# Local attention layers that average the inputs and apply a folded value-output weight

### Which function is being tuned?

```python
def shift_tokens(t):
    a, s = jnp.split(t, 2, -1)
    s = jnp.pad(s, ((0, 0), (1, 0), (0, 0)))[:, :-1]
    return jnp.concatenate([a, s], -1)

def attn_layer(x, Wqkv, qs, ksc, Wo):
    q, k, v = jnp.split(x @ Wqkv, 3, -1)
    ...                                   # l2norm, scales, rotary on q and k
    # local_attention: each window of 32 queries sees the 64 keys of its own
    # window and of the one before it
    sim = jnp.einsum('bhwie,bhwje->bhwij', bq, bk2) * QK_SCALE
    attn = jax.nn.softmax(jnp.where(mask, -jnp.finfo(sim.dtype).max, sim), -1)
    out = jnp.einsum('bhwij,bhwje->bhwie', attn, bv2)
    ...
    return out @ Wo

for i in range(DEPTH):                    # DEPTH = 6
    x = attn_layer(shift_tokens(x), Wqkv[i], q_scale[i], k_scale[i], Wo[i]) + x
    x = ffn_layer(shift_tokens(x), ln_g[i], ln_b[i], W1[i], b1[i], W2[i], b2[i]) + x
```

### Which lines change?

Each head's output times its output weight is a sum over keys of the attention weight times (input times value weight times output weight). The change uses this: it never makes the values.

- Once a layer, `wv0` and `wv1` multiply value weight and output weight of each head into one 128x128 matrix per head (`WVO`).
- Once a sequence, 22 DMAs (`xd`) put the shifted inputs into window order (`XW`); the eight DMAs a tile for the values, the piece `v` and its copy are gone.
- `u0` and `u1` replace `o`: each multiplies the 64 inputs of a window pair, as a 64x128 stationary operand, with the softmax weights of eight heads at once.
- `wo` has sixteen products (one a head, contraction over 128 features) instead of eight (two heads each).
- ScalarE's `uT0`, `uT1` replace `vn` and `oT`.
- The planned times of all pieces are other ones; the two halves of the scores, `s0` and `s1`, now stand next to each other. There are three buffers `XS` instead of four.

```diff
-            if piece == "v":
-                p = claim("v", n)
-                pe.matmul(p[:, 0:512], xs, wqkv[:, 2048:2560], start=True, stop=True)
-                pe.matmul(p[:, 512:1024], xs, wqkv[:, 2560:3072], start=True, stop=True).then_inc(*S.v_ps.up())
-            if piece == "o":
...
-                for e in range(4):
-                    for blk in range(4):
-                        for c in (2 * e, 2 * e + 1):
-                            for u in range(2):
...
-                                i = pe.matmul(p[64 * (c % 2):64 * (c % 2) + 64, 512 * u + 128 * e + 32 * blk:512 * u + 128 * e + 32 * blk + 32],
-                                              v, pT[half, q0:q0 + 32], start=True, stop=True, skip_group_check=True)
+            if piece in ("u0", "u1"):
+                g = int(piece[1])
+                pe.wait_ge(*S.PT.at(n + 1))
+                pe.wait_ge(*xw[m % 2].at(352 * (m // 2 + 1)))
...
+                for blk in range(2):
+                    for u in range(2):
+                        half = slice(64 * u, 64 * u + 64)
+                        i = pe.matmul(p[:, 512 * u:512 * u + 512].rearrange("p (c b q) -> p c b q", c=8, b=2)[:, :, blk, :],
+                                      w[half, k % 2, 2 * g + blk, :], pT[half, g, :, blk, :], start=True, stop=True,
+                                      skip_group_check=True)
             if piece == "wo":
-                for c in range(8):
-                    i = pe.matmul(p[:, 0:128], o[:, c, :], wo[:, c, :], start=(c == 0), stop=(c == 7))
+                for u in range(2):
+                    for c in range(8):
+                        i = pe.matmul(p[:, 0:128], o[:, u, c, :], w[:, u, c, :], start=(u == c == 0), stop=(u == 1 and c == 7))
+        def fold(piece, l):
...
+            for c in range(4):
+                for u in range(2):
+                    i = pe.matmul(p[:, 512 * u + 128 * c:512 * u + 128 * c + 128], wvT[half, 4 * g + c, :], wo[half, 4 * g + c, :],
+                                  start=True, stop=True, skip_group_check=True)
-            if piece == "vn":
-                act.activation(VN[n % 3], ps("v", n), ACT.Copy).then_inc(*S.vn.up())
-            if piece == "oT":
-                act.activation(OT[n % 2], ps("o", n).rearrange("p (c q) -> p c q", c=8), ACT.Copy).then_inc(*S.oT.up())
+            if piece in ("uT0", "uT1"):
+                act.activation(UT[n % 2][:, :, :, 64 * g:64 * g + 64],
+                               ps(f"u{g}", n).rearrange("p (u c q) -> p u c q", u=2, c=8), ACT.Copy).then_inc(*uT[g].up())
-    TILE = {"q1": 999, "q0": 1401, "sq1": 1620, "ro1": 1906, "ro0": 1925, "sq0": 1965, "ssum": 2373, "radd1": 2611,
-            "radd0": 2660, "rt": 2714, "halo": 3047, "nrm1": 3153, "t1": 3243, "nrm0": 3267, "kT": 3653, "t0": 3679,
-            "qT": 4344, "v": 4525, "s0": 4629, "s1": 5135, "vn": 5275, "vd": 5578, "mx": 5817, "ex": 6084,
-            "sum": 6578, "pn": 6759, "p": 6942, "PT": 7468, "o": 7478, "oT": 8280, "wo": 9611, "xxa": 10157}
+    TILE = {"radd1": 527, "radd0": 612, "q1": 781, "sq1": 1048, "q0": 1107, "ro1": 1109, "nrm0": 1119, "sq0": 1405,
+            "ro0": 1597, "nrm1": 1619, "ssum": 1634, "halo": 1942, "rt": 2157, "t1": 3368, "kT": 3549, "t0": 4299,
+            "qT": 4510, "s0": 4686, "s1": 4687, "mx": 4966, "pn": 5400, "ex": 5798, "sum": 6386, "p": 6680,
+            "PT": 6774, "u1": 7512, "u0": 7609, "uT1": 7666, "uT0": 7750, "wo": 8266, "xxa": 8426}
-    BATCH = {"sh": 0, "xs": 598, ... "fo": 26001, "xxf": 26619}
+    BATCH = {"xs": 0, "sh": 78, "xd": 4612, ... "fo": 23219, "xxf": 23497}
```

More of the change, by code:

```diff
@@ L47 @@
     "cbo": ((1, 128), F32),
-    "dWqkv": ((DEPTH, 128, 3072), F32),
+    "dWqk": ((DEPTH, 128, 2048), F32),
+    "dWvT": ((DEPTH, 128, 8, 128), F32),
     "dsc": ((DEPTH, 4, 64), F32),
@@ L1191, in phase_d @@
     XR, XX, ident, identb, maskd, mhalf = K.XR, K.XX, K.ident, K.identb, K.maskd, K.mhalf
-    L, wqkv, wo, w1, w2, b1, ln, rope, scb = W.L, W.wqkv, W.wo, W.w1, W.w2, W.b1, W.ln, W.rope, W.scb
+    L, wqk, wvT, wo, w1, w2, b1, ln, rope, scb = W.L, W.wqk, W.wvT, W.wo, W.w1, W.w2, W.b1, W.ln, W.rope, W.scb
     C.fence()
@@ L1195, in phase_d @@
     S = C.signals(
-        "step_dve step_pool sh_ps q_ps k_ps qt_ps kt_ps s_ps p_ps v_ps o_ps wo_ps ft_ps fg_ps fa_ps fo_ps",
-        "xs sq_q sq_k rt qT kT ex PT vn oT fn fzT fge en",
+        "step_dve step_pool sh_ps q_ps k_ps qt_ps kt_ps s_ps p_ps u0_ps u1_ps wo_ps wv0_ps wv1_ps ft_ps fg_ps fa_ps fo_ps",
+        "xs sq_q sq_k rt qT kT ex PT uT0 uT1 we0 we1 fn fzT fge en",
         "ro_q ro_k ssum sub rc xxa fone fstat fgm xxf estat xe",
         "radd_q radd_k nrm_q nrm_k halo pn frs tab ers zeroed",
-        "v0 v1 fs0 fs1 fs2 stored")
+        "xw0 xw1 fs0 fs1 fs2 stored")
     qk_ps, sq, ro, radd, nrm, t_ps = ((S.q_ps, S.k_ps), (S.sq_q, S.sq_k), (S.ro_q, S.ro_k), (S.radd_q, S.radd_k),
                                       (S.nrm_q, S.nrm_k), (S.qt_ps, S.kt_ps))
-    ld_qk, s_v = (L.ld_q, L.ld_k), (S.v0, S.v1)
+    ld_qk, u_ps, uT = (L.ld_q, L.ld_k), (S.u0_ps, S.u1_ps), (S.uT0, S.uT1)
+    wv_ps, we, xw = (S.wv0_ps, S.wv1_ps), (S.we0, S.we1), (S.xw0, S.xw1)
     tabs = [sb([128, 2, 4, 64]) for _ in range(2)]
     st2, nb2 = [stats(C) for _ in range(4)], [sb([128, 2]) for _ in range(4)]
-    NXS, NKT, NF, NT = 4, 3, 3, 2 * NB
+    NXS, NKT, NF, NT = 3, 3, 3, 2 * NB
     XS = [sb([128, 32 + 256]) for _ in range(NXS)]
@@ L1213, in phase_d @@
     PP = [sb([128, 16, 64]) for _ in range(3)]
-    VN = [sb([128, 1024]) for _ in range(3)]
-    VW = [sb([128, 3, 512]) for _ in range(2)]
+    XW = [sb([128, 2, 4, 128]) for _ in range(2)]
+    WVO = [sb([128, 2, 8, 128]) for _ in range(2)]
     PT = [sb([128, 1024]) for _ in range(2)]
-    OT = [sb([128, 8, 128]) for _ in range(2)]
+    UT = [sb([128, 2, 8, 128]) for _ in range(2)]
     SM = [sb([128, 3, 16]) for _ in range(3)]
     FB = [(stats(C), sb([128, 2]), sb([128, 2, 128]), sb([128, 2, 128]), sb([128, 3, 256])) for _ in range(NF)]
-    TILE = {"q1": 999, "q0": 1401, "sq1": 1620, "ro1": 1906, "ro0": 1925, "sq0": 1965, "ssum": 2373, "radd1": 2611,
[3 rows of a table removed]
[L1225 to L1228, removed]
+    TILE = {"radd1": 527, "radd0": 612, "q1": 781, "sq1": 1048, "q0": 1107, "ro1": 1109, "nrm0": 1119, "sq0": 1405,
[3 rows of a table added]
+    BATCH = {"xs": 0, "sh": 78, "xd": 4612, "fd": 9481, "frs": 12427, "fst": 12598, "fn": 15381, "fzT": 16086,
+             "ft": 16162, "fg": 18233, "fge": 18353, "fa": 18897, "fgm": 19057, "fo": 23219, "xxf": 23497}
+    LAYER = {"tab": 16000, "lvo": 8000, "wv0": 15677, "wv1": 15678, "we0": 15771, "we1": 15772,
+             "lqk": 32207, "lln": 46136, "lw1": 48997, "lb1": 49107, "lw2": 53419}
+    EDGE = {"e0": 25397, "e1": 26497, "e2": 28397, "e3": 28447, "out": 30797}
     order = [(1000 * (NT * l + k) + t, piece, l, k) for piece, t in TILE.items() for l in range(depth) for k in range(NT)]
@@ L1231, in phase_d @@
     order += [(1000 * NT * l + t, piece, l + 1, 0) for piece, t in LAYER.items() for l in range(depth - 1)]
+    order += [(-4000 + n, piece, 0, 0) for n, piece in enumerate(("wv0", "wv1", "we0", "we1"))]
     end0 = 1000 * NT * (depth - 1)
@@ L1235, in phase_d @@
     order = [x[1:] for x in sorted(order)]
-    freed = {"sh": S.xs, "q0": S.ro_q, "q1": S.ro_k, "t0": S.qT, "t1": S.kT, "s0": S.sub, "p": S.PT, "v": S.vn, "o": S.oT,
-             "wo": S.xxa, "ft": S.fzT, "fg": S.fge, "fa": S.fgm, "fo": S.xxf}
-    frees = {"sh": "xs", "q0": "ro0", "q1": "ro1", "t0": "qT", "t1": "kT", "s0": "mx", "p": "PT", "v": "vn", "o": "oT",
+    freed = {"sh": S.xs, "q0": S.ro_q, "q1": S.ro_k, "t0": S.qT, "t1": S.kT, "s0": S.sub, "p": S.PT, "u0": S.uT0, "u1": S.uT1,
+             "wv0": S.we0, "wv1": S.we1, "wo": S.xxa, "ft": S.fzT, "fg": S.fge, "fa": S.fgm, "fo": S.xxf}
+    frees = {"sh": "xs", "q0": "ro0", "q1": "ro1", "t0": "qT", "t1": "kT", "s0": "mx", "p": "PT", "u0": "uT0", "u1": "uT1",
              "wo": "xxa", "ft": "fzT", "fg": "fge", "fa": "fgm", "fo": "xxf"}
@@ L1246, in phase_d @@
             bufs.take((piece, l * NB + k), 1000 * (l * NT + 2 * k) + BATCH[frees[piece]])
+        if piece in ("wv0", "wv1"):
+            bufs.take((piece, l), 1000 * NT * (l - 1) + LAYER["we" + piece[2]] if l else -1000)
     def ps(what, n):
@@ L1265, in tile @@
                     pe.wait_ge(*ld_qk[g].at(16 * l + 16))
-                p, w = claim(piece, n), wqkv[:, 1024 * g:1024 * g + 1024]
+                p, w = claim(piece, n), wqk[:, 1024 * g:1024 * g + 1024]
                 pe.matmul(p[:, 0:512], xs, w[:, 0:512], start=True, stop=True)
@@ L1334, in tile @@
-            if piece == "wo":
[L1335 to L1338, removed]
-                for c in range(8):
-                    i = pe.matmul(p[:, 0:128], o[:, c, :], wo[:, c, :], start=(c == 0), stop=(c == 7))
-                i.then_inc(*S.wo_ps.up())
+            if piece in ("u0", "u1"):
+                g = int(piece[1])
```

(113 more changed lines are left out.)

11 lines of the change are left out of this document (removed).

### What does the profiler show before the change?

The page is one execution under the profiler, slowest core; times in us unless marked ns, Lnnn a source line. Parts: engine busy times, 40 slices in busy tenths (PEclk is TensorE's granted clock), DMA queues, the critical chain, the costliest instruction groups (busy, mean ns, idle before and its releaser), DMA issues.

```text
span 4454.2 us, 182201 instructions
## 1 busy us (share of the span) xinstructions
PE 3995.9 (90%) x79168; PEld 2929.8 (66%) x79168; DVE 3362.1 (75%) x6090; ACT 3370.5 (76%) x5129; POOL 2877.6 (65%) x2623
## 2 busy tenths in 40 slices
PE   7888456666887999999999999999999999999998
PEld 5666345455664667777777767777777767777777
DVE  4665898983555878787888877787888877887875
ACT  4665788884454878888888888887888888888886
POOL 1111788882435877776777777777777777777774
PEclk9999787878998999999999999999999999999999
DMA  2000000000000222222222222222222222222222
GB/s 63 2 2 2 1 1 1 1 1 28 2 2 8 61 66 57 70 64 56 64 67 66 62 61 59 71 62 57 62 59 73 63 58 60 70 66 56 62 56 64
DMA packets 173226, 201.21 MB, mean 45 GB/s; under 512 B 82256, under 2 KB 93712, under 8 KB 172304
## 3 DMA queue, kind: packets, MB, share of 16 engines
q1 hardware_dynamic: 172432, 189.56, 16.8%
HBM read 23.79 MB, written 2.10 MB: 6 GB/s over the span
## 4 chain that ended last, share of the span: by engine, by line
PE 72%; issue 8%; DVE 7%; POOL 6%; ACT 5%; DMA 0%; POOLq 0%; DVEq 0%; ACTq 0%; SPq 0%
PE ps L1331 8%; PE ps L1267 8%; PE ps L1340 7%; PE ps L1268 7%; PE ps L1297 6%; PE ps L1276 5%; PE ps L1315 4%; PE ps L1316 3%; PE ps L1370 3%; PE ps L1364 3%; PE ps L1381 3%; PE ps L1308 2%; DVE arena L616 2%; PE ps L362 2%; PE ps L1287 1%
## 5 line engine op out<-in xcount | busy, mean ns | idle before, releaser
L1605 POOL TENSOR_TENSOR arena<-arena 128x1024 f32<-128x1024 f32 x384 | 722.9, 1904 | 346.9 <-ACT arena L1415 346.9
L1599 POOL TENSOR_TENSOR arena<-arena 128x1024 f32<-128x1024 f32 x384 | 902.1, 2371 | 7.2 <-DVE arena L1507 7.2
L1506 DVE TENSOR_TENSOR arena<-ps,arena 128x1024 f32<-128x1024 f32 x384 | 466.7, 1215 | 189.4 <-ACT arena L1399 183.1
L1618 POOL TENSOR_TENSOR arena<-arena 128x1024 f32<-128x1024 f32 x192 | 365.5, 1904 | 310.3 <-DVE arena L1535 310.3
L1331 PEld LDWEIGHTS ps<-arena 64*64 64x64 f32 x24576 | 381.3, 135 | 166.4 <-issue 165.8
L226 POOL TENSOR_SCALAR arena<-arena 128x2 f32<-128x2 f32 x256 | 73.9, 288 | 611.7 <-DVE arena L220 600.6
L1507 DVE TENSOR_TENSOR arena<-ps,arena 128x1024 f32<-128x1024 f32 x384 | 465.8, 1213 | 0.0
L1515 DVE TENSOR_REDUCE arena<-arena 128x32 f32<-128x2048 f32 x192 | 437.8, 2280 | 0.7 <-issue 0.7
L1267 PE MATMUL ps<-arena 128*128 128x512 f32 x768 | 427.8, 639 | 5.6 <-DVE arena L1507 2.8
L1340 PEld LDWEIGHTS ps<-arena 128*128 128x128 f32 x3072 | 373.0, 192 | 90.4 <-issue 90.1
L1331 PE MATMUL ps<-arena 64*64 64x32 f32 x24576 | 406.1, 220 | 19.9 <-issue 18.9
(11 more groups left out here) (252 smaller groups left out, 9460.6 us busy)
## 6 DMA issues: line engine op xcount, KB each, us to landing
arena<-arena SPq DMA_DIRECT2D x768, 128.0 KB
arena<-arena SPq DMA_DIRECT2D x864, 64.0 KB
arena<-in_dWqkv SPq DMA_DIRECT2D x18, 512.0 KB, 4.9
arena<-arena SPq DMA_DIRECT2D x96, 63.5 KB
arena<-in_dWo SPq DMA_DIRECT2D x6, 512.0 KB
arena<-in_x SPq DMA_DIRECT2D x4, 512.0 KB, 7.5
out<-arena SPq DMA_DIRECT2D x8, 256.0 KB, 2.3
arena<-in_dW SPq DMA_DIRECT2D x6, 341.0 KB, 2.9
```

The lines of the kernel that those rows point to most:

```text
L1506: dve.tensor_tensor(o1, p.rearrange("p (h e) -> p h e", h=16), bc(cs, 1, 16), ALU.mult)
L1599: pool.tensor_tensor(a1[:, half], a1[:, half], T2[:, half], ALU.add).then_inc(*radd[g].up())
L1605: pool.tensor_tensor(a3, a3, bc(ss[:, 16 * g:16 * g + 16], 2, 64), ALU.mult).then_inc(*nrm[g].up())
```

### How long did it take before?

| what | value |
|---|---|
| time, median of 3 runs | 4451.77 us |
| the profiled execution: its time / its span | 4455.55 us / 4454.2 us |
| TensorE matmul busy | 3995.9 us (90%), 79168 instructions |
| TensorE weight load busy | 2929.8 us (66%) |
| VectorE busy | 3362.1 us (75%) |
| ScalarE busy | 3370.5 us (76%) |
| GpSimd busy | 2877.6 us (65%) |
| the chain that ended last | TensorE 72%, issue 8%, VectorE 7%, GpSimd 6%, ScalarE 5% |

### What happened to the run time?

New time over old: 0.9964, so close to no change.

The changed kernel takes 4439.99 us (median of 16 runs, 4427.06 to 4450.76) against 4455.09 us for the kernel before (16 runs beside it, 4450.44 to 4466.47). The ratio is 0.9964 with a 95% interval of 0.9954 to 0.9974: 0.36% faster, or some 15 us. The profiled executions have spans of 4441.8 us and 4454.2 us.

The account below looks back on a forecast made before the run. TensorE was taken to bound the local layers: over 192 tiles, 3.79 us added against 3.82 us removed each, plus 15 us for the fold, less 18.9 us of issue waits and 15 us at the end, gave 4435 us (4385 to 4500).

Parts of the forecast that it names:

- the likeliest side faster: Whole kernel: chances of 0.48 for faster by over 0.2%, 0.2 for within 0.2%, 0.32 for slower.
- The exchange of products: TensorE, each local-layer tile: 3.79 us of products added against 3.82 us removed, net nothing.
- The new products of 64 rows by 256 columns: TensorE, `u0` and `u1`: 16 instructions at 0.12 us each, 1.92 us added a tile.
- The eight further output products: TensorE, `wo`: another 1.87 us a tile, the time the existing eight products (16 instructions) take.
- The fold of the weights: TensorE, once a layer: 32 instructions add some 2 to 3 us a layer, 15 us in all.
- The overlap of the row halves: TensorE, `u0` and `u1`: two alternating row halves overlap, so 0.12 us an instruction instead of about 0.23 us alone.
- The 64 by 32 blocks lose their 18.9 us of waits for issue: TensorE, removed output blocks: 18.9 us of issue waits vanish, as 96 fewer products' instructions a tile are fetched.
- The shorter plan: End of the kernel: the plan is three tiles shorter from first to last piece, put at 15 us saved.
- The strongest way to the other side: TensorE, `u0` and `u1`: halves don't overlap, 3.64 us a tile instead of 1.92, kernel about 4760 us; half lost, about 4600.

### Why was the prediction right, and where it missed?

The prediction was 4435 us, between 4385 and 4500 us, with the likeliest side faster; 4439.99 us was measured, 0.36% faster. The sum came out, but several of its parts were far off and cancelled.

**The main cause.** The outcome is small because a gain of 110 us in TensorE's work met a new loss of 94 us in TensorE's instruction supply. In the local layers the exchanged products cost 31 us less and the untouched ones 79 us less. Idle time that the profile puts down to "issue", that is to no engine, rose from 34.0 to 127.8 us, nearly all of it inside the scores, the 128 short products of queries and keys in each tile, which the change put in one run. TensorE's instructions arrive in packets of 16 KB, 256 instructions each, and its gaps end 2.2 to 2.9 us after such a packet's fetch begins. With the scores parted again by two long products, and nothing else changed, that idle time fell from 121 to 1.5 us between 1600 and 4300 us; with the scores joined in the kernel before, and nothing else changed, it rose from 34 to 121.5 us in the local layers and the kernel from 4457.56 to 4539.69 us. Both show that the run of short products causes it. That it waits for the fetch is shown by the places: all 81 "issue" gaps over 0.25 us of the changed kernel stand at the same one of every 256 instructions, and so do all 48 of the kernel before. No run changed the fetches alone. Taking the idle time away did not give the 94 us back: the kernel with the scores parted took 4418.47 us, 21.5 us less, since 60 us of new waits for other engines, nearly all for VectorE, and 40 us of dearer products took most of its place.

**The exchange of products, forecast as nothing: too dear by 34 us.** The forecast was 3.79 us added for 3.82 us removed in each tile, 6 us in all. Measured over 192 tiles, 3.66 us were added for 3.87 us removed, 40 us in all. The new products of 64 rows by 256 columns were put at 1.92 us and took 1.87 us. The eight further output products were put at 1.87 us, the time of the eight that were there, and took 1.79 us: a change to products on a part of the array stands at the end of the piece, and it is paid once for eight or for sixteen. The fold of the weights was put at 15 us and took 12.9 us.

**The overlap of the row halves: right in size, not in the reason given.** The prediction took 0.12 us an instruction since "two halves of the rows alternate". With the two halves in blocks instead of alternating, an instruction still took 0.117 us. With all products read from one half alone (the lower half's inputs left out) it took 0.216 us and the kernel 4635.55 us. So the overlap is real, and it is worth 195 us of the whole kernel, but the instructions need not alternate one by one. In the run on one half, two transpositions started ahead of products that stand before them in the program, as they would if a free half need not wait for the busy one; which half they used the trace doesn't tell.

**"The 64 by 32 blocks lose their 18.9 us of waits for issue": the step that failed.** It counted instructions, and fewer instructions (100 matmuls a tile less; the forecast's 96 leave out the four of the values) did mean fewer fetches, 481 packets for 629. But what a fetch costs depends on how long the instructions last that are left to run when it begins. The blocks' waits did go. In their place came a run of as many still shorter products, 12.4 ns each from start to start for the blocks' 15.6 ns, with transpositions instead of long products right ahead of it, and it brought 126.1 us. Forecast was 19 us less idle time and measured 94 us more, a miss of 113 us. The diff showed it, as the two halves of the scores now stand side by side, and the prediction said nothing about it. How much of the difference between blocks and scores is the shorter product and how much the work ahead of the run, no run tells apart.

**The untouched products, not in the forecast at all: 79 us missed on the other side.** Before the change TensorE went from products on the whole array to products on a part of it three times a tile, and back; after it, once, since transpositions, `u0`, `u1`, the weights' transposition and the scores form one run. A change costs about 0.1 us at the long product beside it: the same product of 512 columns takes 0.96 us from start to start when it comes behind the scores (3006.48 to 3007.44 us) and 0.86 us when it doesn't (3008.52 to 3009.38 us). This agrees with the Trainium skill (TensorEngine Tiling (Array Packing), Key Properties): changing the tiling mode drains the engine. Four changes are gone. Three of them stood at untouched products, which over 192 tiles makes an estimated 58 us; the fourth stood between the blocks and the values and is part of the exchange. The transpositions of queries and keys became 27 us cheaper too: sixteen of them take 0.64 us ahead of whole-array products and 0.55 us ahead of other transpositions. More time at half clock made the products some 10 us dearer. That comes to 75 us, near the 79, but the split is an estimate. Putting one such run back, by parting the scores, made the same products 40 us dearer, where two changes more would make 38 us; that the two figures meet is in part chance, as waits and the clock also have a share in the 40 us.

**The shorter plan, 15 us at the end: wrong.** The first scores start 6.7 us later than before (1439.3 for 1432.6 us), and from the end of the last scores to the end of the kernel it is 66.5 us for 64.0 us. The plan's units are not time at the edges.

**Was the range well made?** The strongest way to the other side was taken to be the loss of the overlap, at about 4760 us. The run with one half alone came to 4635.55 us, with "issue" idle time of 35 us in place of 128 us. The forecast time was near the measured one by luck: a miss of 113 us on the fetches and one of some 15 us at the edges met misses of 79 us on the untouched products and of 34 us on the exchange. A plan with the same products and the scores parted already runs at 4418.47 us, though it pays 60 us in new waits, nearly all for VectorE.

### What carries over to other kernels?

Idle time marked "issue" on the bounding engine belongs to a place in the program, not to a number of instructions. Look for the longest run of short instructions there, compare its length with the time from a fetch's start to the restart (2.5 us here), and break it with long ones whose results nobody is waiting for. In the changed kernel no stop came within the first 64 products of a run, and a break in the middle was enough. Moving long work into the run also delays its end, and whoever waits for that slot: here 60 of the 126 us won went that way, and 40 more into dearer products. When small-tile pieces can be put next to each other, do so, but not so densely that the instruction supply becomes the limit.

### What did the runs show of the hardware?

- TensorE's instructions come in packets of 16384 bytes, one for 256 instructions (161070 and 123253 instructions, 629 and 481 packets). After such a fetch begins, a dry TensorE goes on 2.2 to 2.9 us later (median 2.42 to 2.46 us in three kernels), though the packet itself mostly takes 0.9 to 1.5 us.
- A TensorE that runs dry does so at the same one of every 256 instructions (81 of 81 gaps after, 48 of 48 before).
- Of the 91 times that this place fell on the last 64 of 128 short products TensorE stopped 79 times; of the 74 times on the first 64, never.
- Beside 12 stops of 1.75 to 2.40 us the granted clock fell to half for 3.4 us, which cost 1.7 us in the one measured.
- Products on the upper and the lower 64 rows run side by side: 117 ns an instruction of 256 float32 columns, against 216 ns on one half alone. The order of the halves within eight instructions changed it by less than 1 ns.
- Instructions on TensorE can start before ones that stand ahead of them in the program (3009.51 us before 3009.72 us, with all products ahead on one half of the rows).
- A change between products on the whole array and on a part costs about 0.1 us at the long product beside it, in either direction (0.96 and 0.95 us for 0.86 us), and shows up in no list of waits, only from start to start.
